# One transformer-and-scan kernel: small weights ahead of the input, a low-rank product between a LayerNorm's sums, the last weight chunk finished bank by bank and the output stored in halves

## The chip, the cores and the metric

The kernel runs on one core of a Trainium2 chip, all in float32. The metric is the device time of one launch in microseconds: the median of three runs before the change is 792.68 us (790.41 to 793.86).

## The reference

The input x is 1024 tokens by 512 features. Two layers follow, each with a LayerNorm without weights:

```python
xn = layernorm(x)
x1 = x + taylor_gate_ffn(xn) + expert_mix(xn)      # layer 0
xn = layernorm(x1)
out = x1 + mamba(xn) + xn @ w.T + b + 2.0 * (xn @ (lora_a @ lora_b))   # layer 1
```

Layer 0 has a gated FFN of 512 to 1248 to 512 features, a six-term series whose terms go through 128x512 weights, a base product W_base and a rank-16 mixture of 8 experts with sparsemax weights. Layer 1 is a selective scan: project to 2 x 1024 features, convolve over 4 tokens, silu, make the step sizes dt and the 16 B and C vectors, then for each of 1024 features and 16 states

```python
state = state * exp(dt_t * A) + (dt_t * u_t) * B_t
y_t   = sum_n state[n] * C_t[n]
```

and finally `(y + D*x) * silu(gate) @ W_out.T`, which is added to the output together with a plain product by w, into which the low-rank product lora_a @ lora_b (512x16 by 16x512) is folded once at the start.

## The kernel before, in words

Features lie on partitions, tokens on the free axis. The tokens are done in four blocks c = 0 to 3 of 256 tokens; layer 0 of a block overlaps the scan of the block before. Weights don't stay in SBUF: they stream through a ring of four 512 KB slots (SP's queue, in the order in which TensorE uses them), and through two slots each for the down and the gate weights.

A block's scan is 32 units (2 groups of 4 feature tiles, by 16 states) of two pieces each, 64 pieces `i`. A piece passes through every engine: GpSimd makes `bu` for a unit (three buffers), ScalarE makes `exp` (two PSUM banks), VectorE scans it (`sc:i`, into four `hs` buffers), TensorE turns it (`tp:i`, into one of four PSUM banks), and VectorE (`st:i`) or ScalarE (`cy:i`) weights it with C and adds it up. In block 3 the odd pieces are added by TensorE instead (`ya:i`). After a group's 32 pieces `yt` turns the sums back, VectorE adds them to z (`fin`), GpSimd multiplies z by the gate, and TensorE multiplies z by W_out in four chunks (`wout:0` to `wout:3`, which also carry block c's output sum in the two banks `acc`). `ffn1` opens those two banks with the product by w; it waits until all of the block's z is ready (`s_z`), until the banks are free, and until the folded weights are ready. VectorE's `out` adds the four 128x256 tiles to the residual, ScalarE's queue issues the store.

The order of the work is written out by hand for each of TensorE, VectorE, ScalarE and GpSimd (lines 72 to 301, `TENSOR_ORDER`, `VECTOR_ORDER`, `SCALAR_ORDER`, `GPSIMD_ORDER`). Each has five texts, for the stages b = -1 to 3. A word is `name:i`, then one `+` for each block that it is ahead of b or a `-` for each behind, then `/` and the PSUM bank. Every engine does its words strictly in order and waits where a semaphore isn't up.

At the start, SP issues x's first block, constants, `resw` (small weights, among them lora_a), lora_b. `ab:0` on TensorE turns lora_a, ScalarE copies it out (line 1080), `ab:1` to `ab:4` are its four products with lora_b, each added to w by VectorE (line 872). Beside it stands the first LayerNorm: `xsum0` adds up tiles, `mean0` multiplies by a matrix of 1/512, VectorE subtracts, ScalarE squares, `sqsum0`, `var0`, ScalarE's logarithm and exponential, and VectorE's multiplication (line 904), after which the first large product `base` can start. TensorE's order has ab:0, mean0, ab:1, ab:2, ab:3, var0, ab:4; VectorE's has var0 ahead of ab:3 and ab:4. ScalarE issues the loads of x's blocks 1 to 3 (line 1083) ahead of its copy.

Line 617 is the helper of all matmuls, line 620 of all turns. At a block's end the words that matter here are `dx`, `dt_a`, `dt_c` (step sizes of the next block), `c0` and `hd` (the carried state, without which `sc:0` can't start), `g` (the gate product) and `ffn1-`.

Of the kernel before, what the change touches and what calls it, by code (L numbers as in the profile page):

```python
# [11 lines left out]
P = 128  # L12
# [93 lines left out]
    dx:2/0 tp:6/1 tp:7/2 down:8+ dx:3/1 tp:8/2 tp:9/3 down:9+ tp:10/2 tp:11/3 ffn1- mean1+/0 tp:12/2 tp:13/3
    wout:0- var1+ tp:14/1 tp:15/2 tp:16/3 wout:1- winx:0+/0 winx:1+/1 winx:2+/0 tp:17/2 tp:18/3 winx:3+/1
    tp:19/2 tp:20/3 wout:2- tp:21/2 tp:22/3 wout:3- tp:23/2 tp:24/3 tp:25/2 tp:26/3 tp:27/2 tp:28/3 tp:29/2
    tp:30/3 tp:31/2 yt:0/3 g:2/0 yt:1/2 tp:32/3 tp:33/2 tp:34/1 tp:35/0 g:3/3 tp:36/1 tp:37/3 g:0+/2 tp:38/0
    tp:39/1 tp:40/3 tp:41/2 wx+/0 g:1+/1 rms+ tp:42/2 tp:43/3 tp:44/2 tp:45/3 tp:46/1 ct+/0 dx:0+/2 dx:1+/0  # L110
# [7 lines left out]
    tp:28/1 ya:23 tp:29/2 tp:30/1 ya:25 tp:31/3 ya:27 yt:0/1 tp:32/2 ya:29 tp:33/3 ya:31 tp:34/1 tp:35/2 tp:36/3
    tp:37/0 yo:3/1 ya:35 tp:38/2 tp:39/0 wout:0 wout:1 tp:40/0 tp:41/2 tp:42/3 ya:37 tp:43/0 ya:39 tp:44/2
    tp:45/3 ya:41 tp:46/0 tp:47/2 ya:43 tp:48/3 ya:45 tp:49/0 ya:47 g:3/2 tp:50/0 tp:51/3 ya:49 tp:52/0 tp:53/2  # L120
    ya:51 tp:54/3 tp:55/0 ya:53 tp:56/0 tp:57/2 tp:58/3 tp:59/0 ya:55 ya:57 ya:59 tp:60/0 tp:61/2 tp:62/3
    tp:63/2 ya:61 yt:2/0 ya:63 wout:2 wout:3
# [35 lines left out]
    st:13 sc:17 sc:18 dt_c:3 sc:19 st:14 var1+ st:15 st:16 sc:20 sc:21 sc:22 sc:23 st:17 st:18 sc:24 sc:25 st:19
    st:20 sc:26 sc:27 st:21 st:22 sc:28 sc:29 out- st:23 st:24 sc:30 st:25 st:26 sc:31 st:27 st:28 sc:32 st:29
    st:30 sc:33 st:31 fin:0 sc:34 sc:35 fin:1 g:2 sc:36 st:34 sc:37 g:3 sc:38 sc:39 sc:40 st:35 st:36 st:37  # L160
    sc:41 sc:42 g:0+ st:38 st:39 st:40 st:41 sc:43 sc:44 sc:45 sc:46 sc:47 st:42 st:43 g:1+ rms+ st:44 st:45
    st:46 sc:48 sc:49 st:47 sc:50 st:48 st:49 dt_c:0+ sc:51 sc:52 sc:53 st:50 st:51 sc:54 st:52 st:53 sc:55
# [1294 lines left out]
```

## Time and profile before

| | us |
|---|---|
| median of three runs | 792.68 |
| the profiled execution | 794.33 |
| its span | 792.5 |
| TensorE busy | 740.3 |
| VectorE busy | 581.9 |
| ScalarE busy | 527.6 |
| GpSimd busy | 519.7 |

The profiled execution takes 1.8 us more than its span and is 1.65 us above the median. Engine shares are of the span; "busy" of TensorE counts matmuls whose ends are modelled, and PEclk is the granted clock, 1.00 for 2.4 GHz and 0.50 for 1.2 GHz.

### The profile page before, as it was taken

The numbers are of one execution on the slowest core, as the hardware profiler recorded it, in microseconds if no ns is written. First come the engines' busy times: TensorE is split into PE (matmuls) and PEld (weight loads), VectorE is DVE, ScalarE is ACT, GpSimd is POOL, SyncE is SP. The second block draws the span as 40 slices with busy tenths as digits, with TensorE's granted clock in tenths as the row PEclk, the third lists the DMA queues.
The fourth block names the chain that finished last, engine by engine and source line by source line (L and its number), as shares of the span: only waits on it lengthen the run. The fifth ranks groups of instructions, "written<-read, shape, count | busy, mean of one in ns | idle before, by whom it ended". The sixth has DMA issues, their size and how long they took to land. (4 is left out here: it accounts for less than half of the span.)

```text
span 792.5 us, 12977 instructions
## 1 busy us (share of the span) xinstructions
PE 740.3 (93%) x3956; PEld 645.8 (81%) x3956; DVE 581.9 (73%) x784; ACT 527.6 (67%) x1320; POOL 519.7 (66%) x343
## 2 busy tenths in 40 slices
PE   6999999999999999999999999999978866999985
PEld 2888888888888888888898888898867645899974
DVE  4311275116766899999988899999697798799992
ACT  2122246447657789777698877678779686888880
POOL 0011102139446999987898978787988979986861
PEclk9999999999999999999999999999998967999999
DMA  7355344553533431623244326340302240021000
GB/s 272 105 161 185 121 152 141 159 213 121 187 106 120 143 124 28 227 67 120 83 144 147 121 94 213 107 151 24 134 27 81 94 146 28 27 86 50 1 2 27
DMA packets 35902, 89.92 MB, mean 113 GB/s; under 512 B 4530, under 2 KB 9962, under 8 KB 35834
## 3 DMA queue, kind: packets, MB, share of 16 engines
q1 hardware_dynamic: 29705, 76.96, 29.4%
q10 hardware_dynamic: 6128, 12.13, 4.6%
q8 instruction: 33, 0.54, 0.3%
q14 instruction: 36, 0.29, 0.1%
HBM read 86.91 MB, written 2.16 MB: 112 GB/s over the span
## 5 line engine op out<-in xcount | busy, mean ns | idle before, releaser
L1356 POOL TENSOR_TENSOR bu<-du,Bb 128x1020 f32<-128x1020 f32 (+1 forms) x128 | 300.7, 2361 | 61.2 <-DVE hs L1019 60.6
L1019 DVE TENSOR_TENSOR_SCAN hs<-dA,bu 128x512 f32<-128x512 f32 x256 | 301.4, 1209 | 16.9 <-ACT dA L1229 9.2
L1229 ACT ACTIVATE dA<-dt,negA 128x255 f32<-128x255 f32 x512 | 219.9, 464 | 57.5 <-DVE hs L1019 53.2
L617 PE MATMUL fr<-xn,ring 128*128 128x256 f32 x992 | 222.0, 380 | 0.8 <-DVE h L956 0.8
L617 PEld LDWEIGHTS fr<-xn,ring 128*128 128x128 f32 x992 | 186.5, 190 | 26.0 <-DVE h L956 1.2
L1035 DVE SCALAR_TENSOR_TENSOR yacc<-fr,ct,yacc 128x512 f32<-128x512 f32 x210 | 147.8, 739 | 36.7 <-PE fr L620 36.2
L620 PE MATMUL fr<-cst,hs 128*128 128x128 f32 x1024 | 143.1, 283 | 25.1 <-DVE hs L1019 13.4
L620 PEld LDWEIGHTS fr<-cst,hs 128*128 128x128 f32 x1024 | 121.6, 146 | 43.6 <-issue 17.7
L1284 POOL TENSOR_TENSOR h<-h,sig 128x256 f32<-128x256 f32 x40 | 28.9, 730 | 130.7 <-ACT sig L1073 130.7
L617 PE MATMUL acc<-h,down_sb 128*128 128x256 f32 x320 | 74.7, 379 | 0.1
L617 PEld LDWEIGHTS acc<-h,down_sb 128*128 128x128 f32 x320 | 59.2, 190 | 7.5 <-issue 0.3
L617 PE MATMUL fr<-xn,gate_sb 128*128 128x256 f32 x256 | 60.4, 391 | 2.9 <-ACT yacc L1251 2.2
L617 PE MATMUL acc<-z,ring 128*128 128x256 f32 x256 | 57.7, 380 | 2.5 <-POOL z L1363 2.5
L617 PEld LDWEIGHTS fr<-xn,gate_sb 128*128 128x128 f32 x256 | 49.3, 196 | 10.2 <-ACT yacc L1251 2.5
L617 PEld LDWEIGHTS acc<-z,ring 128*128 128x128 f32 x256 | 47.6, 190 | 8.6 <-POOL z L1363 2.7
L953 DVE TENSOR_SCALAR gcl<-fr 128x256 f32<-128x256 f32 x40 | 16.7, 417 | 46.4 <-PE fr L617 46.3
L1306 POOL TENSOR_TENSOR cv<-cv,pr 128x512 f32<-128x512 f32 x36 | 45.9, 1275 | 5.5 <-ACT pr L1149 2.1
L1069 ACT ACTIVATE sig<-gcl 128x256 f32<-128x256 f32 x40 | 16.3, 408 | 42.0 <-DVE gcl L953 42.0
L617 PE MATMUL acc<-q,ring 128*128 128x256 f32 x192 | 44.2, 380 | 0.0
L617 PEld LDWEIGHTS acc<-q,ring 128*128 128x128 f32 x192 | 35.9, 190 | 5.0 <-DMA ring<-res 0.4
L617 PE MATMUL fr<-cst,q 128*128 128x128 f32 x256 | 33.6, 276 | 2.3 <-ACT q L1251 2.2
L1313 POOL TENSOR_TENSOR u<-cv,cs 128x512 f32<-128x512 f32 x16 | 20.6, 1289 | 20.5 <-ACT cs L1073 20.2
(120 smaller groups left out, 907.2 us busy)
## 6 DMA issues: line engine op xcount, KB each, us to landing
ring<-chunks SPq DMA_DIRECT2D x88, 512.0 KB, 3.5
down_sb<-down_w SPq DMA_DIRECT2D x40, 256.0 KB, 3.0
gate_sb<-gate_w SPq DMA_DIRECT2D x32, 256.0 KB, 3.6
Bb<-bcast ACTq DMA_DIRECT2D x16, 512.0 KB, 4.7
ring<-res SPq DMA_DIRECT2D x12, 512.0 KB, 3.6
ring<-res SPq DMA_DIRECT2D x12, 256.0 KB, 2.7
out_t<-xx ACTq DMA_DIRECT2D x4, 512.0 KB, 3.2
xx<-x_t ACTq DMA_DIRECT2D x3, 512.0 KB, 10.1
```

Source lines behind the costliest of these rows:

```text
L617: return nc.tensor.matmul(out, w, x, start=start, stop=stop, skip_group_check=True)
L620: return nc.tensor.matmul(out, x, ident, start=True, stop=True, is_transpose=True, skip_group_check=True)
L953: V.tensor_scalar(gcl[:, at % 3, 0:tb], psum(s, i, c)[:, 0:tb], FLOOR, None, ALU.max).then_inc(s_gcl, 1)
L1019: V.tensor_tensor_scan(hs[:, K % NHS, cols], dA[p % 2][:, :], bu[:, K % NBU, cols], 0.0, ALU.mult, ALU.add).then_inc(s_scan, 1)
L1035: V.scalar_tensor_tensor(y, psum("tp", i, c)[:, :], ct[:, c % 2, tc, n:n + 1], y, ALU.mult, ALU.add).then_inc(s_stt, 1)
L1069: A(out, src, ACT.Exp, scale=-1.0).then_inc(sem_, 1)
L1229: m = A(dA[p % 2][:, d * tb + 1:(d + 1) * tb], dt[:, j, 1:tb], ACT.Exp, scale=negA[:, j, n:n + 1])
L1284: TT(hh, hh, sig[:, i % 3, 0:tb], ALU.mult).then_inc(s_h, 1)
L1306: TT(cv2, cv2, pr[:, tap, :, 0:tb], ALU.add).then_inc(s_pa, 1)
L1313: TT(u[:, 2 * i:2 * i + 2, 0:tb], cv[:, 2 * (i % 2):2 * (i % 2) + 2, 0:tb], cs[:, :, 0:tb], ALU.mult).then_inc(s_u, 1)
L1356: TT(b, du[:, jg * JG:(jg + 1) * JG, lo:tb], Bb[:, n:n + 1, lo:tb].to_broadcast([P, JG, tb - lo]), ALU.mult).then_inc(s_bu, 1)
```

## The change

Five edits in the program, and newly written order texts for all four engines:

```diff
+        s_wl = sem("s_wl")
@@ SP
-            sp.dma_start(xx[:, 0, :, 0:SIZES[0]], xT[:, :, 0:SIZES[0]]).then_inc(s_x[0], 16)
             sp.dma_start(cst[:, :], consts).then_inc(s_cst, 16)
             sp.dma_start(resw[:, :], res[:, C_ROUTER:]).then_inc(s_res, 16)
             sp.dma_start(lb1_sb, lb1).then_inc(s_lb1, 16)
+            sp.dma_start(xx[:, 0, :, 0:SIZES[0]], xT[:, :, 0:SIZES[0]]).then_inc(s_x[0], 16)
@@ TensorE, wout
+                    if i < 3:
+                        (as before)
+                    else:
+                        for mt in range(KH):
+                            for k in range(2):
+                                m = mm(out_tile(mt, tb), w[:, k, mt * P:(mt + 1) * P], z[:, 2 * i + k, 0:tb], False, k == 1)
+                            if mt == 1:
+                                m.then_inc(s_wl, 1)
+                        m.then_inc(s_wo, 1)
@@ VectorE, out
-                    dve.wait_ge(s_wo, 4 * c + 4)
                     for mt in range(KH):
+                        if mt < 2:
+                            dve.wait_ge(s_wl, c + 1)
+                        else:
+                            dve.wait_ge(s_wo, 4 * c + 4)
@@ ScalarE, store
-                    act.wait_ge(s_out, KH * c + KH)
-                    act.dma_start(outT[:, :, T0[c]:T0[c] + tb], xx[:, c % 4, :, 0:tb]).then_inc(s_store, 16)
+                    for k in (0, 2):
+                        act.wait_ge(s_out, KH * c + k + 2)
+                        act.dma_start(outT[:, k:k + 2, T0[c]:T0[c] + tb], xx[:, c % 4, k:k + 2, 0:tb]).then_inc(s_store, 16)
```

Waits on `s_store` count 32 instead of 16 for a block. Of the orders, the parts that the prediction speaks of:

```diff
 TENSOR_ORDER, first words
-    ab:0+/0 mean0+/1 ab:1+/0 ab:2+/2 ab:3+/3 var0+ ab:4+/0 base+
+    ab:0+/0 ab:1+/0 mean0+/1 ab:2+/2 ab:3+/3 var0+ ab:4+/0 base+
 VECTOR_ORDER, first words
-    xsum0+ mean0+ sqsum0+ ab:1+ ab:2+ var0+ ab:3+ ab:4+ router+
+    xsum0+ mean0+ ab:1+ ab:2+ sqsum0+ ab:3+ ab:4+ var0+ router+
 TENSOR_ORDER, end of stage 2 | start of stage 3
-    dx:2+/1 tp:50/2 ... tp:54/2 dx:3+/0 tp:55/2 ... tp:63/3 yt:2/2 yt:3/3 g:2+/1 | tp:0/2 tp:1/3 ffn1- yo:1/0 tp:2/1
+    g:2+/1 rms+ ... dx:2+/0 tp:56/2 ... tp:63/3 yt:2/2 yt:3/3 dx:3+/0 | ffn1- tp:0/1 tp:1/2 tp:2/3 wout:0- tp:3/0 yo:1/1
 VECTOR_ORDER, end of stage 2 | start of stage 3
-    sc:63 st:62 st:63 dt_c:2+ fin:2 | sc:0 fin:3- sc:1 sc:2 sc:3 g:2 sc:4 sc:5 sc:6 dt_c:3 sc:7 sc:8 st:2
+    sc:63 st:61 st:62 st:63 fin:2 dt_c:2+ fin:3 | sc:0 sc:1 g:2 sc:2 sc:3 sc:4 sc:5 dt_c:3 sc:6 sc:7 st:2
 GPSIMD_ORDER, end of stage 2 | start of stage 3
-    dt_c:1+ bu:31 g:0+ bu:0+ bu:1+ g:1+ e0:0+ bu:2+ c0:0+ dt_c:2+ | fin:2- fin:3- bu:3 bu:4
+    dt_c:1+ bu:31 g:0+ bu:0+ e0:0+ bu:1+ g:1+ bu:2+ c0:0+ fin:2 | fin:3- dt_c:2 bu:3 bu:4
 GPSIMD_ORDER, middle of stage 2
-    csilu:0+ bu:18 csilu:1+ bu:19 fin:0 conv:2+ fin:1 bu:20 conv:3+ csilu:2+ bu:21 bu:22 csilu:3+ ... bu:27 dt_c:0+ bu:28
+    csilu:0+ bu:18 conv:2+ csilu:1+ fin:0 fin:1 bu:19 bu:20 conv:3+ csilu:2+ bu:21 g:2 bu:22 csilu:3+ ... bu:28 dt_c:0+
 TENSOR_ORDER, stage 3: the gate product g:3
-    ya:47 g:3/2 tp:50/0
+    ya:29 g:3/2 yt:0/0 tp:32/3
```

In stages 0 to 2 many other words change place by a few pieces and take other banks; which words there are doesn't change.

## Rows read from the trace of the kernel before

**Rows 1.** The page, part 1: busy us, share of the span, instructions.
```profile
PE 740.3 (93%) x3956; PEld 645.8 (81%) x3956; DVE 581.9 (73%) x784; ACT 527.6 (67%) x1320; POOL 519.7 (66%) x343
```
**Rows 2.** Stretches: length, busy (instructions) of PE, PEld, DVE, ACT, POOL, clock, DMA.
```profile
18.30:580.00 561.70, 556.45 (x2892) 490.62 (x2893) 396.50 (x568) 365.23 (x920) 352.53 (x240) 1.00 0.40 130
580.00:669.90 89.90, 64.42 (x310) 51.45 (x309) 76.81 (x94) 71.03 (x187) 79.87 (x51) 0.81 0.25 83
669.90:777.40 107.50, 101.79 (x710) 93.92 (x708) 98.76 (x105) 87.12 (x208) 83.34 (x46) 0.98 0.09 30
```
**Rows 3.** Timeline of the start: start, us, engine, line, operation [idle before <-releaser].
```profile
1.47 0.60 SPq L533 DMA_DIRECT2D cst<-consts  x1
2.11 0.42 SPq L534 DMA_DIRECT2D resw<-res  x1
...
6.16 1.01 PE L620 MATMUL fr<-cst,resw 128*16 128x128 f32 x4 [6.16 <-DMA resw<-res]
...
6.67 2.07 ACTq L1083 DMA_DIRECT2D xx<-x_t  x3
...
6.97 1.06 PE L617 MATMUL fr<-sm,cst 128*128 128x256 f32 x2
...
8.06 1.22 DVE L897 TENSOR_TENSOR xn<-xx,fr 128x1024 f32<-128x1024 f32 x1 [1.91 <-PE fr L617]
8.79 0.59 ACT L1080 ACTIVATE yacc<-fr 16x512 f32<-16x512 f32 x1 [1.82 <-issue]
...
9.48 5.45 PE L617 MATMUL fr<-yacc 16*128 16x512 f32 x6 [1.46 <-ACT yacc L1080]
10.40 0.69 DVE L856 TENSOR_TENSOR sq<-sq 128x512 f32<-128x512 f32 x1 [1.12 <-ACT sq L1093]
...
14.86 1.22 PE L617 MATMUL fr<-sm,cst 128*128 128x256 f32 x2
...
16.01 2.07 PE L617 MATMUL fr<-yacc 16*128 16x512 f32 x2
...
17.00 1.22 DVE L904 TENSOR_TENSOR xn<-xn,fr 128x1024 f32<-128x1024 f32 x1 [3.05 <-ACT fr L1100]
...
18.28 9.90 PE L617 MATMUL acc<-xn,ring 128*128 128x256 f32 x32 [0.19 <-DVE xn L904]
```
**Rows 4.** Timeline where block 2's scan ends and block 3's begins.
```profile
671.04 0.66 DVE L1047 TENSOR_TENSOR z<-z,fr 128x512 f32<-128x512 f32 x1
...
686.05 1.62 DVE L1035 SCALAR_TENSOR_TENSOR yacc<-fr,ct,yacc 128x512 f32<-128x512 f32 x2 [2.84 <-PE fr L620]
...
669.43 1.27 POOL L1322 TENSOR_TENSOR ee<-ww,ee 128x512 f32<-128x512 f32 x1
...
673.35 2.49 POOL L1363 TENSOR_TENSOR z<-z,gg 128x512 f32<-128x512 f32 x2
...
672.98 1.06 PE L620 MATMUL fr<-cst,hs 128*128 128x128 f32 x8 [0.25 <-DVE hs L1019]
675.95 8.74 PE L617 MATMUL acc<-xn,w 128*128 128x256 f32 x32 [1.90 <-issue]
```
**Rows 5.** Timeline within block 2's second half.
```profile
618.31 1.22 DVE L1019 TENSOR_TENSOR_SCAN hs<-dA,bu 128x512 f32<-128x512 f32 x1 [2.37 <-issue]
```
**Rows 6.** Timeline of the last microseconds.
```profile
779.93 7.17 PE L617 MATMUL acc<-z,ring 128*128 128x256 f32 x32 [2.52 <-POOL z L1363]
787.15 1.66 DVE L1052 SCALAR_TENSOR_TENSOR xx<-acc,resw,xx 128x256 f32<-128x256 f32 x4 [8.95 <-PE acc L617]
788.84 0.56 ACTq L1086 DMA_DIRECT2D out_t<-xx  x1
```
**Rows 7.** The page, part 6: DMA issues, KB each, median us from issue to landing.
```profile
ring<-res SPq DMA_DIRECT2D x12, 512.0 KB, 3.6
ring<-res SPq DMA_DIRECT2D x12, 256.0 KB, 2.7
out_t<-xx ACTq DMA_DIRECT2D x4, 512.0 KB, 3.2
```

More of the change, by code:

```diff
@@ L106 @@
[L106 to L110, printed above, removed]
@@ L118 @@
[L118 to L122, printed above, removed]
+    var1+ tp:6/2 tp:7/0 tp:8/3 wout:2- tp:9/0 winx:0+/1 winx:1+/0 tp:10/1 router++/2 tp:11/1 tp:12/3 tp:13/2
@@ new lines @@
+    tp:14/0 wout:3- tp:15/1 updelta++/3 winx:2+/0 tp:16/1 tp:17/2 base++ tp:18/0 tp:19/1 tp:20/2 tp:21/3
+    lora++/0 experts++ winx:3+/1 tp:22/2 tp:23/3 tay:0++ tp:24/0 tp:25/1 loraout++ g:2/0 tp:26/1 tp:27/2
+    gu:0++/3 tp:28/0 tp:29/1 g:3/2 tp:30/0 tp:31/1 gu:1++/3 yt:0/0 yt:1/1 tp:32/2 tay:1++ tp:33/0 tp:34/1
+    tp:35/2 wx+/3 tp:36/0 tp:37/1 gu:2++/2 rms+ tp:38/0 tp:39/1 down:0++ tp:40/0 tp:41/1 ct+/2 dx:0+/3 dx:1+/2
+    tay:2++ tp:42/0 tp:43/1 down:1++ tp:44/0 tp:45/1 g:0+/3 tp:46/0 tp:47/1 tay:3++ down:2++ tp:48/0 tp:49/1
@@ new lines @@
+    gu:3++/3 tp:50/0 tp:51/1 gu:4++/2 tp:52/0 tp:53/1 gu:5++/3 gu:6++/0 tp:54/1 tp:55/2 tp:56/3 down:3++ tp:57/1
+    gu:7++/2 tp:58/0 tp:59/1 gu:8++/3 tp:60/0
+    """,
+    """
+    tp:61-/1 down:4+ tp:62-/0 down:5+ tp:63-/0 yt:2-/1 gu:9+/2 yt:3-/0 tp:0/1 tp:1/3 down:6+ tp:2/0 tp:3/1 g:1/3
+    dx:2/0 tp:4/1 dx:3/2 tp:5/3 down:7+ tp:6/1 tp:7/3 down:8+ tp:8/1 down:9+ tp:9/3 tp:10/1 tp:11/3 ffn1-
+    mean1+/0 tp:12/1 tp:13/3 wout:0- var1+ tp:14/1 tp:15/2 tp:16/3 wout:1- winx:0+/0 winx:1+/1 winx:2+/0 tp:17/2
@@ L158 @@
[L158 to L162, printed above, removed]
@@ new lines @@
+    sc:16 mean1+ st:12 st:13 sc:17 sc:18 dt_c:3 sc:19 st:14 var1+ st:15 st:16 sc:20 sc:21 sc:22 sc:23 st:17
+    sc:24 sc:25 st:18 st:19 sc:26 sc:27 st:20 st:21 sc:28 sc:29 out- st:22 st:23 sc:30 st:24 st:25 sc:31 st:26
+    st:27 st:28 st:29 st:30 st:31 sc:32 sc:33 g:2 fin:0 fin:1 sc:34 sc:35 sc:36 g:3 st:34 st:35 sc:37 sc:38
+    sc:39 st:36 st:37 st:38 st:39 g:0+ sc:40 sc:41 sc:42 st:40 st:41 g:1+ sc:43 sc:44 sc:45 sc:46 sc:47 sc:48
+    rms+ st:42 st:43 sc:49 st:44 st:45 sc:50 st:46 st:47 sc:51 st:48 dt_c:0+ st:49 st:50 sc:52 st:51 sc:53 sc:54
@@ L183 @@
     xload++ ab:0- mean0- var0- updelta- experts- power- gu:0- gu:1- gu:2- gu:3- gu:4- gu:5- gu:6- gu:7- gu:8-
-    mean0 gu:9- var0 updelta mean1- experts power gu:0 var1- gu:1 gu:2 winx:0- winx:1- csilu:0- winx:2- skip:0-
+    mean0 gu:9- var0 gu:0 mean1- updelta var1- experts power gu:1 gu:2 winx:0- winx:1- csilu:0- winx:2- skip:0-
     skip:1- csilu:1- winx:3- skip:2- skip:3- csilu:2- skip:4- skip:5- csilu:3- skip:6- skip:7- wx- rms- bw-
@@ L187 @@
     save:0- gu:6 exp:4- exp:5- save:1- exp:6- gu:7 exp:7- exp:8- save:2- exp:9- save:3- cy:0- mean0+ cy:1-
-    exp:10- gu:8 var0+ exp:11- gu:9 save:4- exp:12- exp:13- save:5- g:1- updelta+ experts+ power+ dt_a:2-
-    dt_c:2- dt_a:3- dt_c:3- mean1 exp:14- exp:15- var1 gu:0+ save:6- exp:16- exp:17- save:7- exp:18- winx:0
-    exp:19- tap:0 winx:1 save:8- tap:1 exp:20- exp:21- save:9- csilu:0 exp:22- exp:23- save:10- winx:2 exp:24-
+    exp:10- gu:8 var0+ exp:11- save:4- gu:9 exp:12- exp:13- save:5- g:1- dt_a:2- dt_c:2- dt_a:3- updelta+
+    dt_c:3- power+ experts+ mean1 exp:14- exp:15- save:6- var1 gu:0+ exp:16- exp:17- save:7- exp:18- winx:0
+    exp:19- save:8- tap:0 winx:1 tap:1 exp:20- exp:21- save:9- csilu:0 exp:22- exp:23- save:10- winx:2 exp:24-
     exp:25- save:11- tap:2 csilu:1 exp:26- exp:27- save:12- gu:1+ exp:28- exp:29- winx:3 exp:30- save:13-
@@ L200 @@
-    hd:9 exp:15 exp:16 winx:0+ tap:0+ winx:1+ save:7 exp:17 exp:18 hd:10 tap:1+ skip:0 skip:1 skip:2 skip:3
-    skip:4 skip:5 skip:6 skip:7 csilu:0+ save:8 exp:19 hd:11 exp:20 updelta++ save:9 exp:21 winx:2+ tap:2+
-    power++ save:10 exp:22 hd:12 exp:23 hd:13 store- csilu:1+ exp:24 save:11 exp:25 hd:14 g:2 exp:26 save:12
-    exp:27 hd:15 winx:3+ tap:3+ save:13 exp:28 hd:16 exp:29 experts++ csilu:2+ save:14 exp:30 exp:31 hd:17 g:3
-    exp:32 save:15 exp:33 hd:18 csilu:3+ exp:34 gu:0++ save:16 hd:19 cy:32 exp:35 exp:36 gu:1++ save:17 hd:20
@@ L210 @@
-    """,
-    """
-    save:31- exp:1 hd:2 exp:2 gu:8+ save:0 exp:3 hd:3 exp:4 save:1 exp:5 hd:4 exp:6 cy:0 cy:1 gu:9+ save:2 exp:7
-    hd:5 exp:8 g:0 save:3 exp:9 hd:6 exp:10 g:1 save:4 exp:11 exp:12 hd:7 dt_a:2 save:5 exp:13 hd:8 dt_c:2
+    hd:6 exp:9 exp:10 dt_a:3 mean1+ save:4 hd:7 exp:11 exp:12 dt_c:3 var1+ save:5 hd:8 exp:13 exp:14 e0:1 save:6
+    hd:9 exp:15 exp:16 winx:0+ tap:0+ winx:1+ save:7 hd:10 exp:17 exp:18 tap:1+ skip:0 skip:1 skip:2 skip:3
+    skip:4 skip:5 skip:6 skip:7 csilu:0+ save:8 exp:19 hd:11 exp:20 updelta++ save:9 hd:12 exp:21 winx:2+ tap:2+
@@ new lines @@
+    power++ save:10 exp:22 exp:23 hd:13 csilu:1+ exp:24 save:11 exp:25 experts++ exp:26 winx:3+ tap:3+ save:12
+    exp:27 exp:28 hd:14 hd:15 csilu:2+ save:13 hd:16 exp:29 exp:30 store- g:2 save:14 exp:31 exp:32 hd:17 gu:0++
+    csilu:3+ save:15 hd:18 exp:33 exp:34 g:3 save:16 hd:19 exp:35 exp:36 cy:32 gu:1++ save:17 hd:20 exp:37
+    exp:38 cy:33 save:18 hd:21 exp:39 exp:40 wx+ save:19 hd:22 exp:41 exp:42 rms+ save:20 hd:23 exp:43 gu:2++
+    ct+ bw+ exp:44 dt_a:0+ save:21 exp:45 exp:46 hd:24 dt_c:0+ save:22 exp:47 hd:25 bc:0+ bc:1+ exp:48 dt_a:1+
@@ L231 @@
-    exp:38 cy:32 cy:33 exp:39 exp:40 cy:35 hd:20 hd:21 cy:37 exp:41 hd:22 cy:39 exp:42 exp:43 hd:23 exp:44
-    exp:45 hd:24 exp:46 exp:47 hd:25 exp:48 cy:41 exp:49 hd:26 cy:43 exp:50 cy:45 exp:51 hd:27 cy:47 exp:52
-    cy:49 exp:53 hd:28 exp:54 exp:55 hd:29 exp:56 cy:51 g:3 exp:57 exp:58 cy:53 cy:55 exp:59 exp:60 hd:30 hd:31
-    exp:61 cy:57 exp:62 cy:59 exp:63 cy:61 cy:63 store
+    save:9 hd:11 hd:12 exp:21 exp:22 save:10 hd:13 e0:1 exp:23 exp:24 winx:0+ tap:0+ save:11 hd:14 winx:1+
+    exp:25 tap:1+ save:12 hd:15 exp:26 exp:27 csilu:0+ save:13 hd:16 exp:28 exp:29 exp:30 skip:0 skip:1 save:14
@@ new lines @@
+    skip:2 skip:3 skip:4 skip:5 skip:6 skip:7 exp:31 hd:17 exp:32 winx:2+ tap:2+ save:15 hd:18 exp:33 csilu:1+
+    save:16 exp:34 exp:35 cy:32 hd:19 cy:33 exp:36 save:17 winx:3+ tap:3+ hd:20 exp:37 exp:38 csilu:2+ save:18
+    exp:39 exp:40 hd:21 g:2 save:19 hd:22 exp:41 csilu:3+ exp:42 save:20 exp:43 hd:23 g:3 exp:44 store- save:21
+    hd:24 exp:45 exp:46 wx+ save:22 hd:25 exp:47 exp:48 rms+ save:23 hd:26 exp:49 ct+ exp:50 bw+ dt_a:0+ save:24
+    exp:51 exp:52 hd:27 bc:0+ bc:1+ bc:2+ dt_c:0+ save:25 exp:53 hd:28 exp:54 dt_a:1+ save:26 exp:55 exp:56
@@ L235 @@
+    cy:59 exp:62 exp:63 cy:61 cy:63 store
     """,
```

157 lines of the change are left out of this document (75 added, 82 removed).

## The prediction

> **What bounds the kernel now.** I read the busy shares first: TensorE is busy 93% of the span, the others 66 to 73% [rows 1]. A share over the whole says little, so I read busy time by stretch next [rows 2]. From 18.3 to 580 us TensorE is busy 556.45 of 561.7 us: it is the bound, 5.25 us are idle, and whatever moves its first large product moves all of this stretch. From 580 to 669.9 us it is busy 64 of 90 us; VectorE (77) and GpSimd (80) carry the scan, with 13.1 us of VectorE idle. From 669.9 to 777.4 us, the last block's scan, TensorE (101.8 of 107.5) and VectorE (98.8) are both near their limit: 5.7 and 8.7 us idle. Then comes a pure chain: W_out, four additions, store [rows 6]. So four places are to be priced: the start, the PE-bound stretch, the change of block near 670 us, and the end.
>
> **The start: +2.4 us.** Before: base starts at 18.28 [rows 3]. What held it is the order, not the sums: the squares' sum begins at 10.40 and ends 1.15 later, at 11.55, but var0's matmul stands behind ab:3 in TensorE's queue and starts at 14.86. I walk the new order with the same durations. With x last, constants and resw are issued 0.7 us sooner (1.47 to 0.75), so ab:0 can start near 5.46 and ScalarE's three x loads, 2.07 us of its queue, end near 8.04. They still stand ahead of the copy (0.59), so ab:1 starts near 8.75, not at once after ab:0. One ab is 5.45/3 = 1.82 us. The mean, which ran at 6.97, now stands behind ab:1 and starts at 10.6: 3.6 us later, which makes x's own later landing free (1.6 us later, still before 7). VectorE's subtraction starts 1.09 later, 11.7 (8.06 - 6.97). The squares would be ready 2.34 after that (10.40 - 8.06), 14.0, but VectorE has ab:1 and ab:2 in between, 0.69 each by the 128x512 row, until 14.3. Sums end at 15.45, ab:3 before that, so var0's matmul runs 15.45 to 16.7: only 0.6 us later than before. The loss comes after it. VectorE's order now has ab:3 and ab:4 ahead of var0. ab:4 stands behind var0 on TensorE and takes 2.07 us, to 18.7; its addition 0.69, to 19.4; the multiplication 1.22, to 20.6 (before, it began at 17.00, 0.9 after var0's matmul). Base starts at 20.7 against 18.28: +2.4.
> Bounds: if the loads left the copy alone, 2 us less, +0.4. Above, base's 32 records take 9.90 us where the last W_out's take 7.17 [rows 3, 6]; if a gap of 2 us ahead of base lengthens the slow part by the same difference again, +5.1. I take 2.4, the walked chain. It is paid in full: nothing but TensorE's own queue stands between 18.3 and 580.
> The Trainium skill (TensorE: Matmul & The Clock Gate, Part 1) has the array run at 1.2 GHz until it has been kept busy, and fall back when it idles. By it the earlier ab:1 might warm the clock sooner and the new gap might cool it; the first base records here agree that it is cold at 18 us, and which effect wins no row before shows. The sum stays.
>
> **The PE-bound stretch: 0 (-3 to +4).** The matmuls of 18.3 to 580 are the same, in another order and with other banks. At most the 5.25 us idle can go; a bank held longer can add as much. Nearest row: the idle itself [rows 2]. Zero, since I find no stall that the new order surely makes or removes. gu:0++ now stands between down:9+ and mean1+ and covers the residual and sum that mean1 waits for, where router and updelta did so before.
>
> **Block 2's second half: -0.5 us (-4 to +4).** VectorE's longest single stall there is 2.37 us at 618.31 [rows 5], where the exp behind a waiting csilu on ScalarE came late. In the new order winx:2 and tap:2 come two pieces earlier on ScalarE and conv:2 a unit earlier on GpSimd, while bu:19 comes later by conv:2 and fin:1. dt_c:0+ stands behind one more bu, which fills a wait of GpSimd. These pull both ways; I take a quarter of the stall, and as ends a third of the 13.1 us idle.
>
> **The change of block: -3.0 us (-5.7 to +3.1).** Before, fin:3 stands behind sc:0 on VectorE (671.04), and on GpSimd dt_c:2 (three operations from 669.43) stands ahead of fin:2 and fin:3 (673.35, 2.49 for both), so ffn1 starts at 675.95 [rows 4]. Now fin:2, dt_c:2+ and fin:3 are VectorE's last words before sc:0 and the two products follow c0:0+ on GpSimd: 669.43 + 2.49 = 671.9. ffn1 starts at about 672.0, 3.95 earlier. tp:0 and tp:1, 0.9 us net (1.06), which ran before it, now run behind: 3.0 gained on TensorE. g:2+ moves to where TensorE idles, dx:3+ takes its place under the same wait: nothing. Does the scan feel it? Before, VectorE waits 2.84 us for tp:2, behind ffn1 [rows 4]. Now ffn1's 8.74 us from 672.0 and three turns end at 682. VectorE has eight scans (1.15 each; the ring of four hs buffers allows just eight), g:2 and dt_c:3 from 670.3: 10.6 us, to 680.9. It waits 1 us instead of 2.84 + 0.9. It delivers sc:0 0.4 later (fin:3 ahead). So VectorE gains 2.3 to 3, TensorE 3, and those two are the bound of the rest. The most is all of TensorE's 5.7 us idle; the least is the slow rival below.
> In exchange for g:3 at 755 us the last third has evenly alternating turns: inside the same range.
>
> **The end: -1.4 us (-1.7 to -0.8).** wout:3's 16 records (half of 7.17 us) now finish acc0 first, 1.8 us before the end. Two additions, 0.83, are then done under TensorE; two remain, so the last store is issued 0.83 earlier than 788.84 [rows 6]. Its 256 KB land sooner than 512: the same source gives 2.7 against 3.6 [rows 7], 0.9; the least is 0. I take 0.6 for a store. The first half's issue (0.56) is over before. The count of matmuls doesn't change.
> The Trainium skill (DMA: Bandwidth & Descriptors, Anatomy of one DMA) puts about 2.0 us fixed and bytes/436e3 us on every DMA and advises large ones: this speaks against halves. By it 512 KB are 3.2 us, as the row has it, and 256 KB 2.6; the end would give 0.83 + 0.6 = 1.4, and the second fixed part runs under the first's cover.
> The other three stores cost ScalarE a second issue of 0.56 each; ScalarE is busy 365 of 562 and 87 of 107 us [rows 2], so nothing; uncovered 1.7 us.
>
> **Sum.** +2.4 + 0 - 0.5 - 3.0 - 1.4 = -2.5 us. Against the profiled execution, 794.33: 791.8. That one lies 1.65 above the median, so against 792.68: 790.2. What a measurement of this kernel can tell from no change is about 0.5%, 4 us: under 788.7 is faster, over 796.6 slower.
>
> **Rivals.**
> 1. The new order frees more: the change of block gives all 5 of TensorE's idle and block 2's second half 3 of VectorE's 13.1: 2.4 - 3 - 5 - 1.4 = -7.0, 785.7. For it: in both stretches the idle is order, not work [rows 2]. Against: TensorE and VectorE trade stalls when both are over 90% busy.
> 2. Slower: ffn1 ahead of the first turns backfires. If z isn't ready sooner (yt:3 or dt_c:2+ late), ffn1 still starts at 675.95, and tp:0 to tp:2 end at 686. VectorE is out of hs buffers at 680.9 and waits 5 us, of which 2.84 + 0.9 were there before, and all of the last block's ya and cy shift by the turns: up to +3.1. With +2.4 and -1.4 that is +4.1, 796.8. It decides from about 1 us of lateness of z. For it: ffn1 blocks the whole queue. Against: the rows let z be ready at 671.9.
> 3. The start isn't what I walked: the clock rises under ab:1, or the first products' wait hides the difference, and the start costs 0.5: -4.4, 788.3. For it: base's first records are slow. Against: in-order queues leave no way around ab:4.
> 4. The store and bank split don't do what they say (landing not shortened): 790.8; in the forecast's range.
>
> **Chances.** Forecast with 4: 0.42 (own range 787 to 793.5). Rival 1: 0.25. Rival 2, with any stall that the reordering makes in the PE-bound stretch: 0.20. Rival 3: 0.13. Faster: rival 1 whole, and about half of 3 and a little of the forecast, 0.36; slower: most of rival 2 and a large start, 0.19; same 0.45. Range: from below rival 1, 784, to above rival 2, 797.5.
>
> **What would show it.** Right: base near 20.7 with VectorE's multiplication behind ab:4; ffn1 of block 2 three to four us earlier relative to sc:0; VectorE's wait before the first st of block 3 near 1 us; two stores at the end, the last about 0.8 us after the last W_out matmul. Wrong: base before 19.5; ffn1 waiting for z after sc:2; TensorE idle over 8 us or under 3 us between base and 580 us after its start; more than 2 us new idle of VectorE from missing turns in block 3.

## The result, and the profile after

The changed kernel takes 787.73 us (median of 6 runs, 786.27 to 789.50) against 793.19 for the kernel before on the same chips (6 runs): a ratio of 0.9937, with a 95% interval of 0.9917 to 0.9957, so 3.4 to 6.6 us less. 790.2 was forecast, from 784 to 797.5. The profiled execution took 787.67 us, its span is 785.9, against 794.33 and 792.5.

Shares of the span on the page of the changed kernel, then busy time by stretch with the bounds moved to where its stages change (columns as in [rows 1, 2]), then the stores on the page:

```profile
PE 739.4 (94%) x3956; PEld 643.4 (82%) x3956; DVE 581.1 (74%) x784; ACT 527.7 (67%) x1320; POOL 518.9 (66%) x343
...
out_t<-xx ACTq DMA_DIRECT2D x8, 256.0 KB, 4.1
```

```profile
18.30:580.00 561.70, 554.85 (x2884) 488.81 (x2885) 394.41 (x566) 365.07 (x918) 351.39 (x239) 1.00 0.39 130
580.00:666.40 86.40, 65.47 (x328) 52.75 (x327) 78.80 (x95) 71.68 (x189) 80.28 (x52) 0.84 0.27 92
666.40:771.00 104.60, 99.26 (x688) 90.98 (x686) 97.13 (x104) 86.32 (x207) 83.30 (x45) 0.98 0.08 26
```

The work is the same in number and within 1 us in time; 6.6 us of idle time are gone. In the middle stretch VectorE idles 7.6 us where it idled 13.1 [rows 2]. The start of the same instruction in both timelines tells where (us from the start of the span):

| instruction | before | after | difference |
|---|---|---|---|
| base of block 0, first weight load | 18.27 | 19.19 | +0.92 |
| base of block 3 | 413.68 | 414.39 | +0.71 |
| scan 24 of block 2 | 573.48 | 574.02 | +0.54 |
| scan 40 | 611.66 | 615.68 | +4.02 |
| scan 48 | 634.83 | 627.61 | -7.22 |
| scan 56 | 650.36 | 646.36 | -4.00 |
| scan 0 of block 3 | 669.90 | 666.45 | -3.45 |
| ffn1 of block 2 | 675.92 | 668.33 | -7.59 |
| scan 16 of block 3 | 698.00 | 695.17 | -2.83 |
| last scan | 772.77 | 768.22 | -4.55 |
| wout:2 of block 3 | 779.93 | 775.18 | -4.75 |
| end | 792.47 | 785.87 | -6.60 |

Scans 40 and 48 stand at other places of VectorE's text than before, so their two rows show the new order and not a gain. The start costs 0.5 to 0.9, the stretch that TensorE bounds gives nothing, block 2's second half gives 4.0, block 3 with its opening 1.3, and the end 1.85. These are two single traces; what of the 4.0 is scatter is told at e3.

**The start.** Timeline of the changed kernel, as in [rows 3]:

```profile
0.72 0.38 SPq L533 DMA_DIRECT2D cst<-consts  x1
...
3.76 1.01 PE L621 MATMUL fr<-cst,resw 128*16 128x128 f32 x4 [3.76 <-DMA resw<-res]
...
4.27 2.03 ACTq L1095 DMA_DIRECT2D xx<-x_t  x3
...
6.35 0.59 ACT L1092 ACTIVATE yacc<-fr 16x512 f32<-16x512 f32 x1 [1.78 <-issue]
...
7.03 2.04 PE L618 MATMUL fr<-yacc 16*128 16x512 f32 x2 [2.26 <-ACT yacc L1092]
...
9.00 1.22 PE L618 MATMUL fr<-sm,cst 128*128 128x256 f32 x2
...
14.06 1.22 PE L618 MATMUL fr<-sm,cst 128*128 128x256 f32 x2
...
15.22 2.07 PE L618 MATMUL fr<-yacc 16*128 16x512 f32 x2
...
17.32 0.69 DVE L881 TENSOR_TENSOR w<-w,fr 128x512 f32<-128x512 f32 x1 [2.67 <-PE fr L618]
17.93 1.21 DVE L913 TENSOR_TENSOR xn<-xn,fr 128x1024 f32<-128x1024 f32 x1
...
19.20 1.22 PE L618 MATMUL acc<-xn,ring 128*128 128x256 f32 x2 [1.91 <-DVE xn L913]
```

Read it from below: base waits 1.91 us for VectorE's multiplication, that stands behind the addition of ab:4, and that waits for TensorE's ab:4, which is queued behind var0's matmul. Above, ScalarE's copy stands behind the three x loads and starts at 6.35. Both were walked. What wasn't is the landing of `resw`: ab:0, which waits for it, starts at 3.76 against 6.16 [rows 3], 2.4 us sooner and not 0.7. In all six traces with the new start `resw` takes 2.4 to 2.5 us from issue to landing, in the eight with the old one 3.7 to 4.2.

**Block 2's second half.** Timeline of the changed kernel (`bu` is GpSimd's product, `ssm` the rms step):

```profile
621.60 4.68 DVE L1028 TENSOR_TENSOR_SCAN hs<-dA,bu 128x512 f32<-128x512 f32 x4
...
626.47 2.34 DVE L1028 TENSOR_TENSOR_SCAN hs<-dA,bu 128x512 f32<-128x512 f32 x2 [0.19 <-ACT dA L1242]
...
627.88 6.99 POOL L1369 TENSOR_TENSOR bu<-du,Bb 128x1020 f32<-128x1020 f32 x3
629.01 0.41 DVE L995 TENSOR_TENSOR ssm<-ssm,fr 64x256 f32<-64x256 f32 x1 [0.20 <-ACT fr L1180]
...
636.90 2.36 POOL L1369 TENSOR_TENSOR bu<-du,Bb 128x1020 f32<-128x1020 f32 x1 [2.04 <-DVE hs L1028]
```

and of the kernel before at the same place:

```profile
627.71 2.34 DVE L1019 TENSOR_TENSOR_SCAN hs<-dA,bu 128x512 f32<-128x512 f32 x2 [1.48 <-ACT dA L1229]
...
632.52 0.40 DVE L986 TENSOR_TENSOR ssm<-ssm,fr 64x256 f32<-64x256 f32 x1
...
637.32 2.35 POOL L1356 TENSOR_TENSOR bu<-du,Bb 128x1020 f32<-128x1020 f32 x1 [3.50 <-DVE hs L1019]
...
641.72 1.26 POOL L1322 TENSOR_TENSOR ee<-ww,ee 128x512 f32<-128x512 f32 x1 [2.05 <-ACT ww L1204]
```

VectorE's text now has scans 43 to 48 in one run ahead of rms; before, 43 to 47, two additions, a gate product, rms and three more additions stood ahead of 48. A `bu` serves two scans, so the run frees its buffers sooner: GpSimd makes three `bu` in one go, and its waits from 610 to 670 us fall from 5.8 us (3.50 and 2.05 the longest) to 3.2 (2.04 the longest). VectorE's own waits in these 60 us, added up in the view of waits, fall from 7.7 us, of which 2.4 have no releaser, to 4.2. That the run of scans is what did it is my reading; see e11.

**The change of block.** Timeline, as in [rows 4]:

```profile
665.77 2.50 POOL L1376 TENSOR_TENSOR z<-z,gg 128x512 f32<-128x512 f32 x2
...
669.57 1.27 POOL L1338 TENSOR_TENSOR dt<-dt,ee 128x512 f32<-128x512 f32 x1
...
668.36 8.82 PE L618 MATMUL acc<-xn,w 128*128 128x256 f32 x32 [1.24 <-issue]
...
670.93 0.60 ACT L1205 ACTIVATE ee<-fr 128x512 f32<-128x512 f32 x1 [1.03 <-POOL dt L1338]
...
673.64 2.34 DVE L1028 TENSOR_TENSOR_SCAN hs<-dA,bu 128x512 f32<-128x512 f32 x2 [2.04 <-ACT dA L1242]
...
683.75 0.75 DVE L1044 SCALAR_TENSOR_TENSOR yacc<-fr,ct,yacc 128x512 f32<-128x512 f32 x1 [1.92 <-PE fr L621]
```

ffn1 now stands 1.91 us behind scan 0 where it stood 6.05 behind. VectorE's 2.84 us before its first turned piece are gone, and 2.04 + 1.92 stand at two other places. In all, VectorE waits 4.0 us in this opening after scan 0, as it did before (0.91, 0.26 and 2.84). The 2.04 come from the same edit: GpSimd's dt_c:2 now stands behind both z products and starts at 668.22, 1.8 us behind scan 0, where it started 0.5 ahead of it (669.43); ScalarE's next step-size word waits 1.03 us for it, and the exp of scan 4 stands behind that word.

**The end.** As in [rows 6]:

```profile
775.18 7.17 PE L618 MATMUL acc<-z,ring 128*128 128x256 f32 x32 [2.52 <-POOL z L1376]
780.67 0.88 DVE L1064 SCALAR_TENSOR_TENSOR xx<-acc,resw,xx 128x256 f32<-128x256 f32 x2 [7.23 <-PE acc L618]
781.58 2.10 ACTq L1099 DMA_DIRECT2D out_t<-xx  x2
782.39 0.88 DVE L1064 SCALAR_TENSOR_TENSOR xx<-acc,resw,xx 128x256 f32<-128x256 f32 x2 [0.85 <-PE acc L618]
```

Two additions run under TensorE, two behind it, done at 783.27; 2.6 us later the span ends. Before, they ended at 788.81 and the span 3.7 us later: the last store, of 512 KB, took 3.2 us to land, and the two last ones of 256 KB take 2.1 each. (The 4.1 us on the page are the median of all eight; the earlier ones, in the middle of the kernel, took up to 10.)

### The profile page after: what moved, and what is told of

It reads as the page before. It is cut to its first block and busy times, and to the rows that moved or that the text cites. A ratio compares the mean times of both kernels' runs of the same rounds, so it can differ in the third digit from the quotient of the medians.

```text
span 785.9 us, 12979 instructions
## 1 busy us (share of the span) xinstructions
PE 739.4 (94%) x3956; PEld 643.4 (82%) x3956; DVE 581.1 (74%) x784; ACT 527.7 (67%) x1320; POOL 518.9 (66%) x343
## 5 line engine op out<-in xcount | busy, mean ns | idle before, releaser
L1028 DVE TENSOR_TENSOR_SCAN hs<-dA,bu 128x512 f32<-128x512 f32 x256 | 299.9, 1207 | 13.1 <-ACT dA L1242 9.3
L1081 ACT ACTIVATE sig<-gcl 128x256 f32<-128x256 f32 x40 | 16.4, 409 | 49.3 <-DVE gcl L962 49.3
L618 PEld LDWEIGHTS fr<-cst,q 128*128 128x128 f32 x256 | 30.9, 192 | 4.2 <-ACT q L1264 3.9
```

The lines of the kernel that those rows point to most:

```text
L618: return nc.tensor.matmul(out, w, x, start=start, stop=stop, skip_group_check=True)
L1028: V.tensor_tensor_scan(hs[:, K % NHS, cols], dA[p % 2][:, :], bu[:, K % NBU, cols], 0.0, ALU.mult, ALU.add).then_inc(s_scan, 1)
L1081: A(out, src, ACT.Exp, scale=-1.0).then_inc(sem_, 1)
```

## The experiments

My theory: the start costs little because its loads land sooner, the second half of block 2 carries the gain, the change of block frees TensorE and only moves VectorE's stalls, and the end is worth 1.9. Rival: the change of block carries it, and the rest is scatter. Each kernel is told by its median and by the ratio to the kernel before in the same rounds (medians 792.41 us for e1 to e4, 793.09 for e5 to e8, 791.84 for e9 to e12); what it gains or loses is by the ratio. Many of the intervals overlap, so sizes under about 1.5 us rest on the traces as well.

**e1: the start alone** on the kernel before.

```diff
-            sp.dma_start(xx[:, 0, :, 0:SIZES[0]], xT[:, :, 0:SIZES[0]]).then_inc(s_x[0], 16)   # first
+            (the same line, behind consts, resw, lb1)
-    ab:0+/0 mean0+/1 ab:1+/0 ...   | xsum0+ mean0+ sqsum0+ ab:1+ ab:2+ var0+ ab:3+ ab:4+
+    ab:0+/0 ab:1+/0 mean0+/1 ...   | xsum0+ mean0+ ab:1+ ab:2+ sqsum0+ ab:3+ ab:4+ var0+
```

> The kernel before with only the start changed: small weights ahead of x on SP, ab:1 ahead of mean0, VectorE's ab:3 and ab:4 ahead of var0. Theory A (the traces, place by place): base starts 0.8 us later than before, because ab:4 stands ahead of the multiplication, and 0.4 to 0.9 of it reach the end: 0 to 1 us slower. Rival (my prediction's walk): 2.4 us slower. Rival B (the start brings the gain, by loads that land sooner): 1 us or more faster.

792.87 us, 1.0004 (0.9990 to 1.0017): +0.3. Base starts at 19.14 in its trace, 0.86 later than before. By the interval the start costs under 1.4 us, not 2.4.

**e2: the end alone**, W_out's last chunk bank by bank and the halves on the kernel before.

```diff
+                        for mt in range(KH):
+                            for k in range(2): ...          # bank by bank, s_wl after mt == 1
+                    for k in (0, 2): (store of outT[:, k:k + 2])
```

> The kernel before, its orders and its start, with only the last W_out chunk bank by bank and the output stored in halves. Theory A: the end after the last matmul shrinks from 5.4 to 3.5 us, nothing else moves: 1.9 us faster (1.6 to 2.1). Rival (my sum: only 0.6 saved in the landing): 1.4 faster. Rival B (the six extra issues delay ScalarE at block changes): 0 to 0.5 us faster.

790.17 us, 0.9959 (0.9941 to 0.9976): -3.2, of which the trace shows 1.87: from wout:2's start to the end 10.67 us where it was 12.54. The other 1.3 have no cause here.

**e8 and e10: the two halves of that edit alone.** e8 has the banks with one store, e10 the halves with the old order of matmuls.

```diff
# e8
+                            if mt == 1: m.then_inc(s_wl, 1)   (store as before)
# e10
+                    for k in (0, 2): act.wait_ge(s_out, KH * c + k + 2); store of half k   (W_out as before)
```

> The kernel before with the last W_out chunk bank by bank and the additions in two waits, but one store of 512 KB. Theory: only the two additions hidden are left of the end's gain, 0.8 us faster; the halves of the store carry the other 1.0 to 1.1. Rival (the bank order moves nothing, the store all): 0 faster. Rival B (the end alone measured 3.2 because bank order frees VectorE in earlier blocks): 2 us faster.

> The kernel before with the output stored in halves, W_out's last chunk and its one wait as before. The last additions end when they did; only the last store is half as large. Theory: 0.9 to 1.1 us of the time from the last issue to the end goes, 1.0 us faster; with the bank split's 0.8 that is the end's gain. Rival (the halves only help because the first is issued 1.7 us ahead): 0.3 us or less.

e8: 792.19 us, 0.9988 (0.9975 to 1.0001), -1.0. e10: 791.59 us, 0.9992 (0.9977 to 1.0007), -0.6. Timeline of the end of e8, then of e10:

```profile
786.25 0.88 DVE L1067 SCALAR_TENSOR_TENSOR xx<-acc,resw,xx 128x256 f32<-128x256 f32 x2 [0.85 <-PE acc L621]
787.16 0.56 ACTq L1101 DMA_DIRECT2D out_t<-xx  x1
```

```profile
784.71 1.66 DVE L1052 SCALAR_TENSOR_TENSOR xx<-acc,resw,xx 128x256 f32<-128x256 f32 x4 [8.96 <-PE acc L617]
785.61 1.16 ACTq L1087 DMA_DIRECT2D out_t<-xx  x2
```

In the traces the banks alone shorten the end by 0.80 us and the halves alone by 1.07: 1.87 together, which is what e2 has. The two are additive. The timed 3.2 of e2 has 1.9 at the edge of its interval (1.9 to 4.7), and its medians differ by 2.2.

**e3: the new order in block 2's second half alone**, from piece 24 to its last words, in all four orders.

```diff
 VECTOR_ORDER, stage 2
-    ... sc:43 sc:44 sc:45 sc:46 sc:47 st:42 st:43 g:1+ rms+ st:44 st:45 st:46 sc:48 ...
+    ... g:1+ sc:43 sc:44 sc:45 sc:46 sc:47 sc:48 rms+ st:42 st:43 ...
```

> The kernel before with the new order from piece 24 of block 2's scan to its last piece, and nothing else. Theory A: this stretch carries the largest part: block 3's sc:0 starts 4 us sooner and the end follows: 3.5 to 4.5 us faster. Rival (the prediction: 0.5 faster, the gain sits in the change of block): under 1 us faster.

791.04 us, 0.9979 (0.9968 to 0.9990): -1.7, under half of what I expected from the two traces. In its own trace the distance to the kernel before grows from 2.4 us at scan 24 to 5.3 at block 3's first scan, 2.9 us, and stays at 5.4 to the end. (Its profiled execution, 788.85, lies well under its median; the first 1.8 us were there before the edit begins, which is why only the growth counts.)

All traces together give the size. From block 1's base to block 3's first scan all kernels do the same work, but for a 0.7 us addition (fin:3) that the new change of block has ahead of that scan:

| kernels | us |
|---|---|
| old second half: e10, e8, e2, e1, before | 526.7, 526.8, 527.7, 527.9, 528.6 |
| new second half on the kernel before: e3, e9, e11 | 524.8, 525.1, 525.6 |
| the changed kernel up to there: e5, e12, after, e7, e6 | 523.6, 524.4, 524.7, 524.9, 524.9 |

No kernel with the new second half is as long as one with the old, so the gain is real. (e4, the old half with fin:3 ahead, has 529.1.) But the trace before is the longest of its group: between medians the gain is 3.0 us, not 4.0, and 2.6 of it come with the new second half alone. TensorE's clock doesn't explain it: from 573.5 to 670 us the granted clock averages 0.81 in e10 and 0.82 before, and e10 is 1.9 us shorter.

**e4: the new order from the change of block on, alone.**

```diff
-    ... g:2+/1 | tp:0/2 tp:1/3 ffn1- yo:1/0 tp:2/1
+    ... g:2+/1 | ffn1- tp:0/1 tp:1/2 tp:2/3 wout:0-
```

> The kernel before with the new order only from after block 2's last piece on: fin:3 ahead of sc:0, both z products ahead of dt_c:2 on GpSimd, ffn1 first, and block 3's order. Theory A: ffn1 starts 3 to 4 us sooner against sc:0, but only 1.2 us of it are left at the end, since VectorE's scan sets the pace of block 3: 1 to 1.5 us faster. Rival (the prediction): 3 us faster. Slow rival: the turns behind ffn1 stall the scan, 0 to 3 us slower.

793.14 us, 1.0010 (0.9999 to 1.0021): +0.8. Its timeline:

```profile
669.48 3.72 PE L620 MATMUL fr<-xn,gate_sb 128*128 128x256 f32 x16 [0.83 <-DVE dt L998]
673.03 7.07 PE L620 MATMUL acc<-xn,w 128*128 128x256 f32 x32
673.24 0.69 DVE L1004 TENSOR_SCALAR gg<-fr 128x512 f32<-128x512 f32 x1 [0.97 <-PE fr L620]
...
686.68 0.75 DVE L1038 SCALAR_TENSOR_TENSOR yacc<-fr,ct,yacc 128x512 f32<-128x512 f32 x1 [1.71 <-PE fr L623]
```

Here the gate product g:2+ still stands ahead of ffn1, which comes 3.1 us nearer to scan 0 instead of 4.1, and VectorE's stall is traded: 2.84 us at one place becomes 0.97, 0.60, 1.71, 0.77 and 0.64 at five. I had expected 1 to 1.5 us less; the interval has 1 just inside it, so it may cost nothing.

This trace ends 1.84 us ahead of the one before, although the kernel isn't faster. Most of that is TensorE's clock. Here are ffn1 and a stretch in it (columns as in [rows 2], the clock the third from last), before and in e1, whose words are the same there:

```profile
675.95 8.74 PE L617 MATMUL acc<-xn,w 128*128 128x256 f32 x32 [1.90 <-issue]
675.80:679.20 3.40, 3.25 (x8) 2.66 (x9) 3.40 (x5) 3.36 (x9) 3.40 (x3) 0.50 0.00 0
```

```profile
675.87 7.14 PE L617 MATMUL acc<-xn,w 128*128 128x256 f32 x32 [0.97 <-issue]
675.80:679.20 3.40, 3.33 (x16) 2.97 (x17) 3.40 (x5) 3.37 (x9) 3.40 (x2) 1.00 0.00 0
```

Where the granted clock is 0.50 for 3.4 us of ffn1 it takes 8.74 us, where it is 1.00 it takes 7.14, and 7.07 in e4. So traces may be compared here only at the same clock. From block 2's last scan to wout:2 of block 3, with ffn1 at full clock, e4 takes 114.6 us and e1, with the old order, 114.0: the edit alone costs 0.6, which agrees with the timed 0.8.

**e7 and e9: the same edit seen from the other side.** e7 is the changed kernel with the order before from the change of block on; e9 is the kernel before with the new order from piece 24 to the end.

```diff
# e7, on the changed kernel
-    ... yt:3/3 dx:3+/0 | ffn1- tp:0/1 tp:1/2 tp:2/3 wout:0-
+    ... yt:3/3 dx:3+/0 | tp:0/2 tp:1/3 ffn1- yo:1/0 tp:2/1
# e9, on the kernel before: e3 and e4 together
```

> The changed kernel with the order before from after block 2's last piece on. If the new change of block and block 3's order cost 0.8 us, as they did on the kernel before, this is 0.5 to 1.5 us faster than the changed kernel: 6 to 7 under before. Rival (the gain of ffn1 ahead shows only together with the rest of the new order): 1 to 2 us slower than the changed kernel: 3.5 to 4.5 under before.

> The kernel before with the new order from piece 24 of block 2 to the very end; start, bank split and stores as before. If block 3's order pays only behind the new second half (alone it was 0.8 slower, undone in the changed kernel it cost about 1.8), this is 3 to 4 us faster than before. If the parts add up (1.7 faster and 0.8 slower): 0.9 us faster.

e7: 789.59 us, 0.9958 (0.9943 to 0.9973); the part taken away was worth 1.7 us by the ratios. e9: 788.92 us, 0.9966 (0.9952 to 0.9981), -2.7, so 1.0 on top of e3. Each of these two differences alone has overlapping intervals; the traces agree with them. From block 2's last scan to wout:2, with ffn1 at 8.5 to 8.9 us, the old order takes 115.8 to 116.2 us (before, e2, e3, e7, e8, e10, e11) and the new one 114.8 to 115.1 (after, e6, e9, e12). So the same edit that cost 0.6 to 0.8 us behind the old second half is worth 0.7 to 1.7 behind the new one. That g:2+ and the step sizes are then out of its way is the likely reason; no run here changes one of them alone.

**e11: of the second half, one swap undone.** dt_c:0+ goes back ahead of bu:28 on GpSimd (in e3).

```diff
-    ... bu:26 bu:27 bu:28 dt_c:0+ bu:29 ...
+    ... bu:26 bu:27 dt_c:0+ bu:28 bu:29 ...
```

> The kernel with only the new second half of block 2 (the one that was 1.7 us faster), with GpSimd's dt_c:0 ahead of bu:28 again. If bu:28 in front fills GpSimd's wait for ScalarE and that wait carries the gain: block 3's sc:0 comes 1.5 to 2.4 us later than there, and most of the 1.7 is gone. Rival (the gain is the earlier scans 43 to 48 ahead of rms, so step sizes and B come sooner): sc:0 moves by under 0.5 us.

791.65 us, 0.9994 (0.9980 to 1.0007). Timed it is 1.2 us behind e3 by the ratios, with intervals that overlap. Its trace stands 2.8 us behind e3's already at scan 24 and 3.2 at scan 32, both ahead of the swap, and 3.2 at block 3's first scan. GpSimd's wait for ScalarE is back (2.29 us), and block 3 doesn't start later for it. So the swap itself moves nothing. It isn't the cause; the run of scans ahead of rms remains as the likely one, and wasn't tried by itself.

**e5 and e6: the start's loss taken away** on the changed kernel. e5 puts VectorE's var0 ahead of ab:3 and ab:4; e6 also puts ScalarE's copy ahead of its x loads.

```diff
# e5, VECTOR_ORDER
-    ... sqsum0+ ab:3+ ab:4+ var0+ ...
+    ... sqsum0+ var0+ ab:3+ ab:4+ ...
# e6, SCALAR_ORDER as well
-    xload++
+    ab:0+ xload++
```

> The changed kernel with VectorE's var0 ahead of ab:3 and ab:4 again. If ab:4 ahead of the multiplication costs what the walk says, base starts at 17.4 to 17.6 instead of 19.2 and all later marks move by as much: 1.5 to 1.8 us faster than the changed kernel, 6.5 to 7 under the kernel before. Rival (what the start gives is taken back by the slow clock of base's first records): base starts sooner, but the marks after base by under 0.5 us.

> The same, and ScalarE's copy of the turned lora_a ahead of its three x loads. ab:1 starts 2 us sooner, the mean waits only for x: base at about 16.2, 3 us before the changed kernel's 19.2. Theory A: up to 3 us under the changed kernel at the end. Rival (clock): base takes 32 records at the slow rate where it now takes 9.1 us for them, so half or less of the 3 us is left.

e5: 786.01 us, 0.9914 (0.9897 to 0.9931), -6.8 against before. e6: **783.96 us, 0.9887 (0.9868 to 0.9906), -9.0**, the best version of all. Timeline of e6:

```profile
4.82 0.59 ACT L1092 ACTIVATE yacc<-fr 16x512 f32<-16x512 f32 x1 [0.23 <-PE fr L621]
...
5.53 2.04 PE L618 MATMUL fr<-yacc 16*128 16x512 f32 x2 [0.75 <-ACT yacc L1092]
...
15.24 1.22 DVE L913 TENSOR_TENSOR xn<-xn,fr 128x1024 f32<-128x1024 f32 x1 [2.19 <-ACT fr L1113]
16.38 1.28 DVE L881 TENSOR_TENSOR w<-w,fr 128x512 f32<-128x512 f32 x2
```

The multiplication no longer waits for ab:4; both additions follow it. Base starts at 16.51 instead of 19.20, and later instructions stand 3.3 us earlier than in the changed kernel; by the ratios e5 is 1.8 and e6 4.0 us faster than that.

**e12: x ahead of lora_b**, on e6.

```diff
+            sp.dma_start(xx[:, 0, :, 0:SIZES[0]], xT[:, :, 0:SIZES[0]]).then_inc(s_x[0], 16)
             sp.dma_start(lb1_sb, lb1).then_inc(s_lb1, 16)
-            sp.dma_start(xx[:, 0, :, 0:SIZES[0]], xT[:, :, 0:SIZES[0]]).then_inc(s_x[0], 16)
```

> The kernel with both mends at the start, and x issued ahead of lora_b instead of behind it. x lands 0.45 us sooner, and the mean waits for x there: base starts 0.4 us sooner, at 16.0; the end moves by 0.4, within what five rounds can tell. Rival: lora_b comes late for ab:1 and gives it back: 0.

785.39 us, 0.9917 (0.9896 to 0.9938): behind e6 by 2.4 us by the ratios (the intervals touch), by 1.4 by the medians and by 0.8 in the traces. Its timeline:

```profile
1.62 0.67 SPq L535 DMA_DIRECT2D xx<-x_t  x1
2.34 0.61 SPq L536 DMA_DIRECT2D yacc<-lb  x1
...
6.91 2.04 PE L618 MATMUL fr<-yacc 16*128 16x512 f32 x2 [2.13 <-DMA yacc<-lb]
```

lora_b, issued 0.72 us later than in e6, keeps TensorE waiting 2.13 us; ab:1 starts at 6.91 instead of 5.53 and base at 17.35 instead of 16.51. It lands at 6.77 where it landed at 5.40 in e6. This looks like the effect of e1 in reverse, a small load that lands late behind the 512 KB of x; but lora_b's landing ahead of x also varies, from 4.00 to 5.40 us in five traces, so how much of the 1.37 is the place in the queue stays open.

## Why the prediction was right

The time lies 2.5 us under the forecast and in its own range of 787 to 793.5, but the gain is twice the forecast one, and it came that near partly by terms that cancel, which is luck: predicted +2.4, 0, -0.5, -3.0, -1.4 (sum -2.5), read from the traces +0.54, 0, -4.0, -1.3, -1.85 (sum -6.6; the medians differ by 5.5). Rival 1's 785.7 lies nearer, by 2.0 us. Of the signs set beforehand, "wrong: base before 19.5" came true (19.20); the places of ffn1, of the multiplication and of the two stores came as forecast.

1. **The start (+2.4; measured +0.92 at base, +0.54 later, +0.3 timed).** The order of steps was right in each link, and e5 and e6 show the two links that hold base up, one each. Mis-sized was the landing of constants and `resw`: I moved it by the issue alone, 0.7 us, and it moved by 2.4, with the 512 KB of x no longer ahead of it. ab:1 thereby starts at 7.03, not 8.75, and the whole chain 1.5 us sooner. This was rival 3's size (+0.5), though for another reason than its clock. Base's 32 records take 9.14 us against 9.90 before, so 0.76 us of the later start came back at once. The records show why: they start 0.44 us apart at first and 0.22 apart from 23.2 us on (23.9 before), so 9 of them are slow instead of 13. By the Trainium skill (TensorE: Matmul & The Clock Gate, Part 1) the array's default state is throttled and activity releases it. The two rates agree; but the kernel doesn't set the moment: in the eight traces with the old start it lies anywhere between 21.1 and 24.8 us. So base's later start leaves fewer slow records, and the rest of the 0.76 us is chance.
2. **The PE-bound stretch (0; measured 0.0)**, +0.55 at block 1's base and +0.54 at scan 24 of block 2. Right.
3. **Block 2's second half (-0.5; measured -4.0 between the two traces, -3.0 between the medians of all, -1.7 timed in e3).** This is the step that failed. I priced it by the one longest stall [rows 5] and by GpSimd's reordering at its middle, and didn't walk VectorE's words against the `bu` buffers near piece 48. The run of six scans feeds GpSimd, as I read it (no run has it alone); the idle time of both was there to read, 13.1 and 10.0 us in [rows 2]. Its bound, -4, just held. Of rival 1 this part was right, 3 us here, and the 5 at the change of block wrong.
4. **The change of block (-3.0; measured -1.3 with all of block 3, -1.0 to -1.7 timed behind the new half).** This term was twice too large. ffn1 moved as walked, 4.1 us nearer to scan 0 against 3.95, with z ready at 668.3. But I counted TensorE's gain as the stage's, where VectorE has almost as little slack: its wait of 2.84 fell at its place and came back as 2.04, for an exp behind late step sizes, and 1.92, for a turn behind wout:0. I forecast 1 us of remaining wait; there are 4, and I had put the later dt_c:2 at nothing. Something like rival 2 (ffn1 blocks the queue) appears in e4, at +0.8, not +3.1. Where in block 3 the 1.3 us arise isn't shown.
5. **The end (-1.4; measured -1.85).** The banks gave 0.80 of 0.83. The store gave 1.07 against 0.6 taken; the landing alone went from 3.2 to 2.1 us. The Trainium skill (DMA: Bandwidth & Descriptors, Anatomy of one DMA) gives its fit for DMAs that GpSimd issues, of which the prediction didn't speak; borrowed for this store of ScalarE's queue it is an estimate of 0.6, and the traces decide for 1.07. Its advice to batch is about bandwidth, and doesn't hold for a last store, of which only the part that nothing covers counts. Rival 4 fell.

The parts timed alone, +0.3 for the start, -2.7 for both order changes (e9) and -3.2 for the end, add to -5.6; the whole change has -5.0 by its ratio (3.4 to 6.6). So nothing need be left over, with intervals of 1 to 1.6 us each way.

## What to carry to other kernels

Price a reordering by every engine near its limit, not by the one whose instruction moves: where two were over 90% busy here, a gain of one only moved the stall of the other, unless what it then waited for came earlier too. Before a difference between two traces is put down to an edit, compare the granted clock of the stretch in both. When a chain starts with a small load, issue it ahead of the large ones, and then go through every in-order queue behind it; here the load order paid only once a copy and a multiplication were taken out from behind work that nobody waited for. At the end of this kernel it paid to finish and store by halves, since only the last half is uncovered.
